# A fused macaron block (FP4-quantized FFN, attention, FFN): a later mask transfer, and w's block maxima and scaling ahead of x's statistics

## What was changed

The mask rows' DMA waits until all four attention weights and x have landed. The two DMAs of w_gate_up count on semaphores of their own. The block maxima of the first 640 columns are taken when the first DMA has landed, those of the last 128 when the second has. On VectorE w's scale, reciprocal and norm stand ahead of x's statistics, its first rounding behind the variance and ahead of the shifts, and its second rounding ahead of w_down's scale.

```diff
--- before.py
+++ after.py
@@ -224,6 +224,7 @@
 
 
         s_x, s_wgu, s_wdn, s_wa, s_out = sem("x_loaded"), sem("w_gate_up_loaded"), sem("w_down_loaded"), sem("attn_weights_loaded"), sem("stored")
+        s_wgr = sem("w_gate_up_rest_loaded")
         s_zero, s_ident, s_const, s_pads = sem("consts_zeroed"), sem("identity_ready"), sem("consts_ready"), sem("w_pads_zeroed")
         s_mrow, s_qmask = sem("mask_row_ready"), sem("q_mask_loaded")
         QSTEPS = ("amax", "scale", "rec", "norm", "abs", "add", "take")
@@ -270,12 +271,14 @@
         def _(sp):
             whole = GU_TILES * P
             sp.dma_start(W[:, 0:whole].rearrange("p (t k) -> p t k", k=C), w_gate_up[0:whole, :].rearrange("(t p) k -> p t k", p=P)).then_inc(s_wgu, 16)
-            sp.dma_start(W[0:2 * I - whole, whole:whole + C], w_gate_up[whole:2 * I, :]).then_inc(s_wgu, 16)
+            sp.dma_start(W[0:2 * I - whole, whole:whole + C], w_gate_up[whole:2 * I, :]).then_inc(s_wgr, 16)
             sp.dma_start(W[:, 2 * IPAD:2 * IPAD + I], w_down).then_inc(s_wdn, 16)
             for to, of in ((wcd[:, :], wc_down), (wqkv[:, 0:HEADS * HD], wq_up), (wqkv[:, HEADS * HD:], wkv_up), (wproj[:, :], wc_proj)):
                 sp.dma_start(to, of).then_inc(s_wa, 16)
 
             sp.wait_ge(s_mrow, 1)
+            sp.wait_ge(s_wa, 16 * 4)
+            sp.wait_ge(s_x, 16)
             sp.dma_start(Q[0:MASKROWS, :, :], mask_row[:, :].unsqueeze(1).to_broadcast([MASKROWS, HEADS, T])).then_inc(s_qmask, 16)
 
             def load_maxima(i, qt):
@@ -728,21 +731,25 @@
                     quantize_h(step, n)
 
             dve.wait_ge(s_pads, 1)
-            dve.wait_ge(s_wgu, 32)
-            quantize_w("amax", 0)
+            whole = GU_TILES * P
+            dve.wait_ge(s_wgu, 16)
+            nc.vector.tensor_reduce(w_amax[:, 0:whole // BLK], blk(W[:, 0:whole]), AX.X, ALU.max, apply_absolute_value=True)
+            dve.wait_ge(s_wgr, 16)
+            nc.vector.tensor_reduce(w_amax[:, whole // BLK:2 * IPAD // BLK], blk(W[:, whole:2 * IPAD]), AX.X, ALU.max,
+                                    apply_absolute_value=True).then_inc(s_ws["amax"], 1)
+            quantize_w("scale", 0)
+            quantize_w("rec", 0)
+            quantize_w("norm", 0)
             dve.wait_ge(s_x, 16)
             statistics(0)
             moments(0)
-            quantize_w("scale", 0)
             variance(0)
-            quantize_w("rec", 0)
-            quantize_w("norm", 0)
+            quantize_w("add", 0)
+            dve.wait_ge(s_wdn, 16)
             shifts(0)
-            dve.wait_ge(s_wdn, 16)
             quantize_w("amax", 1)
-            quantize_w("add", 0)
+            quantize_w("take", 0)
             quantize_w("scale", 1)
-            quantize_w("take", 0)
             quantize_w("rec", 1)
             quantize_x("amax", 0)
             quantize_w("back", 0)
```

## The program it belongs to

```python
def fp4_quant_dequant(x):                      # blocks of 16 along the last dim
    xb = x.reshape(shape[:-1] + (shape[-1] // BLOCK, BLOCK))
    scale = jnp.maximum(jnp.max(jnp.abs(xb), axis=-1, keepdims=True) / 6.0, 1e-12)
    xn = xb / scale
    idx = jnp.searchsorted(_MID, jnp.abs(xn))
    return (_GRID[idx] * jnp.sign(xn) * scale).reshape(shape)

def fp4_linear(x, w):
    return jnp.einsum('bsk,nk->bsn', fp4_quant_dequant(x), fp4_quant_dequant(w))

def ffn(x):                                    # H = 128, I = 352
    gate, y = fp4_linear(x, w_gate), fp4_linear(x, w_up)
    return fp4_linear(jax.nn.silu(gate) * y, w_down)

def attn(x):                                   # 16 heads of 8, one shared k and v head, causal
    latent = x @ Wc_down
    q, kv = (latent @ Wq_up).reshape(...), latent @ Wkv_up
    att = softmax(where(causal, einsum('bthd,bsd->bhts', q, k) * scale, -inf))
    return einsum('bhts,bsd->bthd', att, v).reshape(...) @ Wc_proj

x = x + 0.5 * ffn(layernorm(x))
x = x + attn(layernorm(x))
x = x + 0.5 * ffn(layernorm(x))
```

## The kernel as it stood

| | us |
|---|---|
| median of 3 runs | 125.8 |
| lowest, highest | 125.09, 125.91 |
| the profiled execution's own time | 126.03 |
| span of its slowest core (core 5) | 124.5 |
| spans of all cores | 122.1 to 124.5 |
| busy in the span: PE, DVE, ACT | 95.9, 89.8, 60.7 |

### Profiler output for the unedited kernel

The page is one execution under the profiler, slowest core; times in us unless marked ns, Lnnn a source line. Parts: engine busy times, 40 slices in busy tenths (PEclk is TensorE's granted clock), DMA queues, the critical chain, the costliest instruction groups (busy, mean ns, idle before and its releaser), DMA issues.

```text
span 124.5 us, 2276 instructions; the slowest of 8 cores (122.1 to 124.5 us)
## 1 busy us (share of the span) xinstructions
PE 95.9 (77%) x597; PEld 50.8 (41%) x597; DVE 89.8 (72%) x249; ACT 60.7 (49%) x128; POOL 13.4 (11%) x27
## 2 busy tenths in 40 slices
PE   0493199987896969976989989797899866897672
PEld 0130143553563745644455446433325314643331
DVE  4039898796989367796776959787866968686850
ACT  3000724416271764893696624647876892013320
POOL 6404950000002001000000000011000020100000
PEclk9999756999999999999999999999999999999998
DMA  1899100000000000000000000000000000000000
GB/s 26 190 206 180 37 0 3 0 0 0 0 3 0 5 0 3 0 5 3 3 0 0 5 3 0 0 5 2 6 0 0 0 5 0 21 21 3 0 21 21
DMA packets 3739, 2.41 MB, mean 19 GB/s; under 512 B 656, under 2 KB 3728, under 8 KB 3728
## 3 DMA queue, kind: packets, MB, share of 16 engines
q1 hardware_dynamic: 3200, 2.02, 8.3%
q10 hardware_dynamic: 528, 0.26, 0.8%
HBM read 0.94 MB, written 0.26 MB: 10 GB/s over the span
## 4 chain that ended last, share of the span: by engine, by line
PE 49%; DVE 17%; issue 13%; ACT 11%; DMA 5%; POOL 1%; DVEq 1%; SPq 0%; ACTq 0%; POOLq 0%
PE PS L909 7%; DMA w_raw<-w_gate_up 5%; PE PS L1055 5%; PE PS L932 4%; DVE nmax L692 4%; PE PS L1039 4%; PE PS L933 3%; PE PS L1043 3%; ACT PR L419 3%; PE PS L1019 3%; PE PS L948 3%; PE PS L980 2%; DVE h_round L580 2%; PE PS L942 2%; PE PS L1017 2%
## 5 line engine op out<-in xcount | busy, mean ns | idle before, releaser
L692 DVE TENSOR_REDUCE nmax<-PS 128x2 f32<-128x1024 f32 (+3 forms) x22 | 24.4, 1123 | 6.9 <-PE PS L1019 4.4
L909 PE MATMUL PS<-ident_bf 128*128 128x512 bf16 x85 | 24.8, 439 | 5.6 <-POOL ident_bf L319 4.9
L419 ACT ACTIVATE PR<-PS 128x512 f32<-128x512 f32 x40 | 21.8, 597 | 8.7 <-PE PS L1039 6.7
L909 PEld LDWEIGHTS PS<-ident_bf 128*128 128x128 bf16 x85 | 8.8, 109 | 16.6 <-issue 10.9
L306 POOL TENSOR_TENSOR rstd<-var,minus_half 128x1 f32<-128x1 f32 (+2 forms) x7 | 5.0, 709 | 93.0 <-DVE var L550 93.0
L1055 PE MATMUL PS<-PR,V 128*32 128x512 f32 x80 | 10.5, 604 | 0.0
L403 ACT CAST Q<-PS 48x512 bf16<-48x512 f32 x16 | 8.9, 582 | 1.5 <-PE PS L980 1.4
L1019 PE MATMUL PS<-K,Q 112*128 112x384 bf16 (+1 forms) x32 | 8.8, 297 | 0.0
L948 PE MATMUL PS<-wT,hqT 128*128 128x128 f32 x48 | 6.7, 282 | 2.0 <-ACT hqT L383 2.0
L383 ACT COPY hqT<-PS 128x384 f32<-128x384 f32 x8 | 3.7, 481 | 9.0 <-PE PS L942 9.0
L932 PE MATMUL PS<-wT,xqT 128*128 128x352 f32 x16 | 6.4, 483 | 2.1 <-ACT xqT L371 2.0
(11 more groups left out here) (126 smaller groups left out, 170.0 us busy)
## 6 DMA issues: line engine op xcount, KB each, us to landing
Q<-mask_row SPq DMA_DIRECT2D x1, 1024.0 KB, 10.0
w_raw<-w_gate_up SPq DMA_DIRECT2D x1, 320.0 KB, 4.7
X<-x ACTq DMA_DIRECT2D x1, 256.0 KB, 7.0
out<-X SPq DMA_DIRECT2D x4, 64.0 KB, 1.6
w_raw<-w_down SPq DMA_DIRECT2D x1, 176.0 KB, 7.1
Q<-n_part SPq DMA_DIRECT2D x8, 4.0 KB, 1.7
wproj<-wc_proj SPq DMA_DIRECT2D x1, 64.0 KB, 6.2
w_raw<-w_gate_up SPq DMA_DIRECT2D x1, 32.0 KB, 6.7
```

What stands on the lines that cost most here:

```text
L419: nc.scalar.activation(PR[:, u % PR_SLOTS, hg, :], PS[:, st_bank(at), :], ACT.Exp, scale=SCALE).then_inc(s_exp, 1)
L692: nc.vector.tensor_reduce(to, scores, AX.X, ALU.max, negate=True).then_inc(s_smr, 1)
L909: nc.tensor.matmul(PS[:, bank, :].rearrange("p (n c) -> p n c", c=P), ident_bf[:, :], ident_bf[:, :].unsqueeze(1).to_broadcast([P, 4, P]), ...
```

## Measured

New time over old: 1.0069, so slower.

| | before | after |
|---|---|---|
| median, us | 125.23 (20 executions) | 126.18 (20 executions) |
| lowest, highest | 124.70, 126.05 | 125.79, 126.91 |
| ratio after / before | | 1.0069, 95% interval 1.0051 to 1.0088 |
| span of the slowest core in the profiled execution | 124.5 (core 5) | 124.5 (core 0) |
| first maximum begins, mean and latest of 8 cores | 6.82, 8.35 | 5.95, 6.56 |

The kernel became 0.7% slower, 0.95 us. The median of before in this comparison (125.23 us) is the one to set it against; it is lower than the first three executions of before (125.8 us).

What follows compares the result with a forecast made beforehand. The prediction took the chain of waits through x_hat and the fold to w's transposes on TensorE (17.7 us) as the bound. +0.8, less 0.3 to 0.8 (maxima), less 0.3 to 0.6 (landings): about -0.3, so 125.5 us, range 124.4 to 126.6.

Steps and rivals of the forecast that it cites:

- the loss of x_hat: First 20 us: the power starts about 1.6 us later against the end of the maxima, but x_hat loses only about 0.8 us.
- The give-back: x_hat loses only about 0.8 us of the power's 1.6 us, having waited for w's magnitudes anyway, until 13.14 us.
- w's own rounding ends earlier: VectorE's rounding of w ends earlier, but the fold's chain through x_hat ends last, so that is worth nothing.
- The split maxima: Start of VectorE: if 640 columns land before 8.3 us, most of the 0.95 us maxima leaves the path; summed at 0.3 to 0.8 us.
- the early landing at 5.8 us: First w_gate_up landing on record, 5.8 us against 8.3 us; with one shared semaphore it may mix both pieces, then little leaves.
- The later mask transfer: Without the mask's 1 MB issued at 5.06 us beside x and weights, the last weights may land 0.3 to 0.6 us earlier.
- only the first 20 us change: Waits run through x_hat, the fold's copy and four warming matmuls to 17.7 us; what reaches there moves w's transposes on TensorE.
- the mask's slack: The mask lands some 3 us later than at 15.1 us, far ahead of its first reader at 46 us.
- The way to be slower: 640 columns land no earlier and the mask had cost nothing: x_hat and fold start 0.8 us later, 126.6 us; slower 0.10.

## Afterwards

### Why the prediction was wrong

The forecast was 125.5 us, 0.3 us less than the 125.8 us then measured for the kernel before, with a range of 124.4 to 126.6 us. Measured were 126.18 us against 125.23 us: 0.95 us more. That the time itself lies in the range is partly luck, as the range was built on a start that was 0.57 us too high.

**The main cause.** The new order of VectorE made the kernel slower. Putting w's scale, reciprocal and norm ahead of x's statistics, and w's first rounding ahead of the shifts, lets x_hat (the normalized x) begin 6.61 us after the start of the first block maximum, where it began 4.79 us after it before, on every core to 0.01 us. The order alone took the kernel before from 125.54 to 127.37 us (ratio 1.0146, interval 1.0093 to 1.0198), with x_hat 6.55 us after the maxima; of the loss, 0.75 us is left in the median span of the slowest core when cores with a mean granted clock below 0.96 are left out (123.9 to 124.65 us). With only the order put back and the rest of the change kept, the kernel took 125.09 us (ratio 0.9976, interval 0.9948 to 1.0005), against 1.0069 for the whole change. x_hat stands on the path to the gate matmuls: from the first maximum to the first of them it took 13.58 us before and 15.05 us after, in the mean of the cores. From there to the end a core takes the same 102.4 to 102.6 us in both, unless its clock falls once more on the way.

**The step that failed most: the loss of x_hat, put at 0.8 us, was 1.8 us.** The prediction said that the layer norm's power on GpSimd would start 1.6 us later and that x_hat would get half of it back, having waited for w's magnitudes anyway. The rows of the two slowest cores, in us from the start of the first maximum, give three terms:

| term | before | after | difference |
|---|---|---|---|
| first maximum to start of the power | 2.64 | 4.63 | +1.99 |
| the power's row | 1.02 | 1.62 | +0.60 |
| end of the power to x_hat | 1.13 | 0.36 | -0.77 |
| sum | 4.79 | 6.61 | +1.82 |

The give-back was as forecast. Two terms were not. The start of the power moved by 1.99 us and not 1.6 us. The order alone moved it by 1.92 us; the split of the maxima adds the rest. The three steps need each other's result, so gaps stand between them (0.96 us from the end of the maxima to the norm, 7.53 to 8.49 us, of which 0.64 us are work), where the old order had put x's steps into the gaps. And the power itself was held up by 0.6 us, a term that the sum did not have at all.

**The power was held up by the rounding put ahead of the shifts.** After the change the power's row is 1.62 us long and ends 0.88 us after the rounding on VectorE has ended (10.93 + 0.96 = 11.89 us; 11.15 + 1.62 = 12.77 us). With the rounding moved behind the shifts, and nothing else changed, the row was 1.02 us on all eight cores and x_hat began 6.01 or 6.02 us after the first maximum on five of them: the 0.60 us are the rounding's. The Trainium skill, page "SBUF — State Buffer", section "Who interferes with whom", says that a VectorE instruction with two SBUF inputs contends with a GpSimd instruction that reads SBUF, and that whichever starts first holds the other off to its end. The trace agrees where VectorE starts first: the rounding reads w_mag and w_norm and started 0.22 us ahead of the power. A later power, of two columns, shows the same before the change: it takes 0.87 us where a two-input rounding of VectorE had started 0.22 us ahead of it (37.20 us), and 0.69 us where VectorE ran nothing beside it (46.54 us). Where the power starts first the trace does not agree: in the old order the norm, with two inputs as well, started 0.35 us behind the power, whose row ran on for 0.67 us, and the norm took 0.96 us, as long as with no power beside it. So the row of this power is not the time for which it held VectorE off.

**Moving the rounding away did not pay.** That kernel took 126.90 us (ratio 1.0091, interval 1.0065 to 1.0117). VectorE idled 1.28 us for the power and did the rounding later. GpSimd, done with the power 0.6 us earlier, began its two selects over K earlier too, 0.03 us ahead of w's second rounding, which has two SBUF inputs. The second rounding's row grew from 0.95 to 1.41 us and w_down's scale behind it from 0.17 to 0.60 us, on all eight cores, and w's last step came 0.86 us later. These 0.89 us of longer rows are more than the 0.3 us by which the second rounding began later. That the selects caused them is read from the rows; no run moved the selects. Part of this kernel's time is the clock's: the slowest core had a mean granted clock below 0.96 in 5 of 6 executions.

**"w's own rounding ends earlier" held for the first rounding only.** Counted from the first maximum, w's first rounding ended at 5.95 us before and at 5.37 us with the change. The second ended at 7.33 us before and at 7.85 us with it, behind VectorE's idle 0.99 us ahead of the shift. The last step of w's quantization ended 8.68 us after the first maximum before (17.03 us less 8.35 us) and 9.82 us after it with the change (16.34 us less 6.52 us). So the new order gained on neither path.

**The split maxima, put at 0.3 to 0.8 us, gained nothing on the slowest core.** The prediction doubted the early landing at 5.8 us since both pieces counted on one semaphore, and the doubt was right: counted apart, the pieces land 0.5 us from each other on the slowest core (6.45 and 6.95 us), not 2.5 us. The first maxima take 0.82 us, so the second found their piece there, but two instructions take longer than one, 1.01 us from start to end against 0.95 us. Later mask and split maxima in the old order took 0.9976 of the kernel before, the later mask alone 0.9981, which can't be told apart. The split gives something only where the second piece lands later than the first maxima end: with the old order put back this was so on one core of eight, where the second maxima began 1.04 us behind the first and the split is worth about 0.66 us by estimate (x_hat at 10.47 us in place of 6.34 + 4.79 = 11.13 us).

**The later mask transfer, put at 0.3 to 0.6 us, was not measurable by itself.** Alone it took 125.34 us against 125.54 us (ratio 0.9981, interval 0.9952 to 1.0011). In the profiled executions the maxima began at 5.49 to 8.35 us before (mean 6.82 us) and 5.57 to 7.59 us with it (mean 6.30 us), so half a microsecond of the mean landing may be its work; but with the same transfers as before and the new order alone the mean was 6.55 us, so 0.27 us of it come by chance at least. Maxima at 8.26 us or later are found on three of 16 cores with the transfer at once, and on none of 32 with the later one. Set beside the new order it looks larger (1.0146 without mask and split, 1.0069 with both), but the first of these rests on four executions, three of them with a low clock on the slowest core, and its interval is one per cent wide. What the transfer is worth stays open, between nothing and some 0.5% by the run with it alone.

**What the clock adds to the times.** Beside the low stretch near 12 to 20 us, which all have, some cores have another stretch at 1.2 GHz in the course of the kernel: two cores before in the attention scores at 54 to 58 us, cores of other kernels there or at 100 to 108 us. From the first gates to the end the two of before take 103.9 us in place of 102.4 or 102.5 us, at a mean granted clock of 0.957 and 0.958. Cores with a mean clock below 0.96 were 18 of 184 core executions before, 13 of 80 with the old order put back into the change, 7 of 80 with the later mask transfer alone, 4 of 32 with the new order alone, 6 of 48 with the rounding behind the shifts, and 4 of 160 with the whole change. This count misses some: of nine cores with such a stretch in the profiled executions, five had a mean clock of 0.968 to 0.971. A core with a mean clock below 0.96 was the slowest, or level with it, in 7 of 23, 8 of 10, 3 of 10, 3 of 4, 5 of 6 and 4 of 20 executions. So the clock hides part of the gain of the old order put back, adds to the loss of the order alone, and hardly touched the whole change. The count doesn't follow the start of TensorE's work: the order alone began x_hat latest (13.10 us in the mean) and had 4 of 32. What decides which cores have this stretch stays open.

**What held.** That only the first 20 us change and that x_hat and the fold behind it set the start of TensorE's work was right, and so was the mask's slack: its transfer was issued 3.1 us later and landed 2.1 us later (8.20 + 9.0 = 17.2 us against 5.06 + 10.0 = 15.1 us; the prediction said some 3 us), with no wait for it. The way to be slower that the prediction named was x_hat 0.8 us later with nothing gained on the landings. The direction and the place were right, the conditions were not: the first maxima began 0.87 us earlier in the mean of the two profiled executions, and x_hat lost more than that, 1.82 us. The difference, 0.95 us, meets the 0.95 us of the medians; with one profiled execution of each kernel, that it meets so closely is luck.

### What to carry to other kernels

An engine's wait for a short detour through another engine is a place for work that is needed anyway; moving that work ahead of the detour starts the detour later by its full length and its dependent gaps (1.6 and 0.3 us here), and leaves an idle engine behind (0.99 us). Ahead of moving a VectorE step with two SBUF inputs, look for a short GpSimd step beside it that someone waits for, and see which of them starts first. Then look at what the GpSimd step releases: freed 0.6 us earlier, GpSimd's next work ran beside VectorE's next step, whose row grew by 0.46 us. When data land at scattered times on eight cores, read the distance from landing to the contested step on all of them: in the kernels before and after it was constant to 0.01 us, while two spans of 124.5 us hid a difference of 0.95 us in the medians.

### What the runs showed of the hardware

A four-column power on GpSimd had a row of 1.62 us when VectorE's rounding of 768 columns from two SBUF tiles had started 0.22 us ahead of it, and 1.02 us when no such instruction ran ahead of it. A two-column power took 0.87 us behind such a start and 0.69 us without one. In the other direction the two instructions differ: a two-input norm of 768 columns that started 0.35 us behind a power kept its 0.96 us, and a two-input rounding of 768 columns that started 0.03 us behind a GpSimd select had a row of 1.41 us in place of 0.95 us. Landings of the same two transfers (320 and 32 KB) on eight cores that run the same program spread over 2.9 us (first maxima at 5.49 to 8.35 us). And the mean granted clock was below 0.96 on about one core in ten of the kernel before (18 of 184 core executions); on the two such cores that were profiled it had fallen a second time in the same stretch of the program, at 54 to 58 us, which cost each about 1.4 us (103.9 against 102.5 us from the first gates to the end).
